# A two-layer vision transformer on one core: reordered embedding, and a layer-0 projection that begins on three of five token tiles

## The chip, the core and the metric

The kernel runs on one NeuronCore of a Trainium2 chip. The core has TensorE (PE in the rows; its weight loads are PEld), VectorE (DVE), ScalarE (ACT) and GpSimd (POOL), and the queue of SyncE (SP), which here issues most DMAs. The metric is the device time of one launch in microseconds, lower is better. All engines run their own instruction stream in order; they wait for one another through semaphores that the kernel sets and waits for by hand.

## What is computed

Sixteen images of 3x96x96 are cut into 36 patches of 768 values each. Each patch is layer-normed, projected to 256 values and normed again, and a class token is put ahead of the 36, so there are 16 x 37 = 592 tokens. Two transformer layers follow, each an attention block and an eight-expert block with one expert per token.

```python
h = _L0_tok_ref(x, Wp, bp, ln1_g, ln1_b, ln2_g, ln2_b)     # norm, project, norm
h = jnp.concatenate([broadcast(cls_tok), h], axis=1)       # 37 tokens per image
h = h + _L0_attn_ref(_layernorm(h), ...)                   # rotary q and k, causal softmax
h = h + _L0_ffn_ref(_layernorm(h), ...)                    # 8 experts, relu
h = h + _L1_attn_ref(_layernorm(h), ...)                   # weights rounded to -1, 0, 1
h = h + _L1_ffn_ref(_layernorm(h), ...)                    # 8 experts, silu gate
```

## The kernel before, in words

The 592 tokens lie in five tiles of 128 rows (the last is partly padding). The stage that the change touches is the first sixth of the run: embedding, and the layer-0 query, key and value projection.

**Embedding, VectorE.** `embed_vector` goes through the list `EMBED_STAGES`, which is the order of VectorE's work. "patch" takes statistics of a tile of raw patches, "patch_norm" norms it (L387), "y" adds the bias row to a tile that TensorE has projected and takes statistics (L397, L372, L374, L375), "h" norms that and adds the class-token row (L405, L406, L409) and takes statistics again, and "x" norms the result (L415). Between statistics and the norm that uses them GpSimd raises the variance to the power -0.5 (L429), one tile at a time, in the same order (`EMBED_POWERS`). Before, all five "patch_norm" come first; then the order is y(i), x(i-1), h(i) for each tile.

**Embedding, TensorE.** `turn(i)` transposes a normed patch tile (L468), ScalarE copies it out of PSUM (L457), and `embed(i)` multiplies it by the weights (L478, 12 matmul records). A bias row is six matmuls (L497) against `ln1b_s`, a broadcast of the first norm's bias that ScalarE writes first (L454). `row_constants(i)` (L486) puts the class-token row or the second bias into PSUM banks 6 and 7. Then each normed tile x(i) is transposed (L522, `turn_tensor`) and copied to `xT` by ScalarE (L528).

**Projection.** `project_tensor` computes units: v, q and k for two halves of 296 tokens (each unit L586, four matmul records), and eight units "t" that transpose v per pair of images (L580). ScalarE reads every unit out of PSUM. Before, it starts when all five tiles are in `xT`, and the units take the eight PSUM banks in turn. For the rotary step each q or k unit is copied row-swapped by two DMAs on SP's queue (L609, 16 in all), multiplied on VectorE (`rotate_vector`, L617 and L618), added on GpSimd (L639), and spread over heads there (L809, L811) for the scores matmuls.

**SP's queue** carries, in this order, the inputs, a zero fill of two DRAM buffers (L319), the first three experts' weights (L1052, six DMAs of 1 MB), and then the swaps.

**Layer-1 weights** are rounded to -1, 0, 1 on VectorE in three passes of four instructions (L1324, L1327, L1330) just ahead of the layer-0 rotation. VectorE also adds the output bias to h (L421) there.

The attention that follows (from L545 at the end of `project_tensor` on) is a loop over pairs of images.

## Time and profile before

| | |
|---|---|
| median of 3 runs | 400.12 us (399.53 to 401.8) |
| profiled execution, time | 399.5 us |
| its span | 397.5 us, 2.0 us less |
| TensorE busy | 353.9 us, 89% of the span |
| VectorE busy | 202.0 us, 51% |
| ScalarE busy | 129.6 us, 33% |
| GpSimd busy | 78.3 us, 20% |
| mean granted clock of TensorE | 0.923 of full speed |

All times in rows are counted from the start of the span. The chain of waits lists the pieces of work that ended last, in order of time: start, length, engine and tile. The timeline lists instructions in order of time; in brackets stand the idle time of the engine before one and what ended it. Windows give the busy time of each engine in a stretch and the granted clock of TensorE (PEclk), where 1.00 is 2.4 GHz and 0.50 is 1.2 GHz.

### The profile page before, as it was taken

The page shows a single profiled execution, that of the slowest core. Times are in us where ns is not written, and L with a number is a line of the kernel's source. Part 1 is how long each engine was busy: PE and PEld are TensorE (multiplying, and loading weights), DVE is VectorE, ACT ScalarE, POOL GpSimd, SP SyncE. Part 2 cuts the span into 40 slices and gives each one's busy share as a digit, 9 for nine tenths or more (in the row PEclk, how much of TensorE's full clock was granted, in tenths as well). Part 3 has the DMA queues.
Part 4 walks back from the last instruction along what each step waited for, and adds up shares of the span by engine and source line. Part 5 has one row for each costly group of instructions (what it writes and reads, how often), then busy time and mean ns, then how long its engine had stood idle before and what let it go on. Part 6 is the DMA issues. An engine that isn't in the chain of part 4 may idle for free.

```text
span 397.5 us, 8324 instructions
## 1 busy us (share of the span) xinstructions
PE 353.9 (89%) x3185; PEld 298.9 (75%) x3185; DVE 202.0 (51%) x584; ACT 129.6 (33%) x301; POOL 78.3 (20%) x118
## 2 busy tenths in 40 slices
PE   7699599799789999999488999877699999999994
PEld 5586386577678999998356677645499999999993
DVE  5658844986745032112865587776732242232334
ACT  2414173675012534422035477122111111112220
POOL 1212118730113201004213440011140000000041
PEclk9699599999956999999979999957699999999999
DMA  7999811000792493262790000590034888708823
GB/s 270 258 350 415 345 60 64 2 0 2 246 406 71 144 357 99 78 222 84 265 397 2 2 0 0 209 418 10 2 112 142 307 311 317 315 28 342 320 61 96
DMA packets 20742, 70.85 MB, mean 178 GB/s; under 512 B 4386, under 2 KB 13172, under 8 KB 15716
## 3 DMA queue, kind: packets, MB, share of 16 engines
q1 hardware_dynamic: 19028, 65.81, 44.6%
q0 software_dynamic: 1680, 4.59, 3.3%
q8 instruction: 21, 0.34, 0.4%
q14 instruction: 13, 0.11, 0.1%
HBM read 61.62 MB, written 7.56 MB: 174 GB/s over the span
## 4 chain that ended last, share of the span: by engine, by line
PE 60%; DVE 24%; ACT 4%; DMA 4%; issue 3%; POOL 3%; SPq 1%; DVEq 0%; POOLq 0%; ACTq 0%
PE psum L1142 21%; PE psum L1151 14%; PE psum L586 4%; PE psum L1121 3%; DVE srec L773 3%; PE psum L545 2%; DVE sc L767 2%; DVE smax L763 2%; PE psum L580 2%; PE psum L911 2%; DMA wp_s<-Wp 2%; PE psum L697 2%; POOL rstd L1485 1%; PE psum L478 1%; PE psum L497 1%
## 5 line engine op out<-in xcount | busy, mean ns | idle before, releaser
L1142 PEld LDWEIGHTS psum<-xwT,arena 128*128 128x128 f32 x736 | 84.3, 192 | 1.1 <-issue 0.5
L1142 PE MATMUL psum<-xwT,arena 128*128 128x128 f32 x736 | 84.7, 275 | 0.1
L1151 PE MATMUL psum<-arena,prob 128*128 128x256 f32 x272 | 61.5, 379 | 0.0
L1151 PEld LDWEIGHTS psum<-arena,prob 128*128 128x128 f32 x272 | 50.4, 190 | 6.1
L545 PE MATMUL psum<-causal_b,identb 128*128 128x296 bf16 x286 | 50.4, 327 | 2.5 <-DVE arena L632 0.9
L1285 ACT ACTIVATE act_a<-psum 128x128 f32<-128x128 f32 x72 | 20.0, 278 | 84.9 <-PE psum L1142 84.3
L1211 DVE TENSOR_TENSOR prob<-psum,act_a 128x128 f32<-128x128 f32 x72 | 21.0, 292 | 43.9 <-ACT act_a L1285 43.9
L545 PEld LDWEIGHTS psum<-causal_b,identb 128*128 128x128 bf16 x286 | 29.3, 110 | 16.3 <-DMA xd_z<-slots_out,slot_gi 1.3
L1278 ACT ACTIVATE prob<-psum,par_s 128x128 f32<-128x128 f32 x64 | 23.6, 368 | 38.8 <-PE psum L1142 34.4
L1036 POOL DMA_DIRECT2D slots_out<-zw x15 | 8.3, 552 | 128.8 <-DVE zw L1222 83.2
L773 DVE RECIPROCAL srec<-psum 128x148 f32<-128x148 f32 x16 | 17.3, 1080 | 9.5 <-PE psum L713 9.4
L1485 POOL TENSOR_TENSOR rstd<-veps,cst 128x5 f32<-128x5 f32 x6 | 7.1, 1179 | 76.3 <-DVE veps L340 37.8
L811 POOL TENSOR_TENSOR arena<-arena,cst 128x296 f32<-128x296 f32 x32 | 21.3, 687 | 0.0
L697 PE MATMUL psum<-cst,prob 128*74 128x128 f32 x128 | 17.0, 276 | 3.7 <-ACT prob L844 3.6
L851 ACT ACTIVATE arena<-psum 74x1024 f32<-74x1024 f32 x16 | 16.3, 1022 | 9.9 <-PE psum L697 9.9
L710 PEld LDWEIGHTS psum<-arena 74*32 74x32 f32 x512 | 16.5, 109 | 3.3 <-issue 3.3
L697 PEld LDWEIGHTS psum<-cst,prob 128*74 128x74 f32 x128 | 13.0, 116 | 7.3 <-ACT prob L844 6.3
L710 PE MATMUL psum<-arena 74*32 74x37 f32 x512 | 18.4, 200 | 0.0
L713 PE MATMUL psum<-arena,cst 74*32 74x74 f32 x256 | 17.9, 226 | 0.0
L763 DVE TENSOR_REDUCE smax<-psum 128x16 f32<-128x592 f32 x16 | 12.4, 773 | 10.7 <-PE psum L683 8.3
L1202 DVE TENSOR_SCALAR xwT<-psum,par_s 128x128 f32<-128x128 f32 x16 | 5.8, 406 | 21.3 <-PE psum L1129 15.6
L429 POOL TENSOR_TENSOR rstd<-veps,cst 128x1 f32<-128x1 f32 x15 | 10.0, 668 | 33.2 <-DVE veps L375 33.2
(217 smaller groups left out, 530.0 us busy)
## 6 DMA issues: line engine op xcount, KB each, us to landing
arena<-w SPq DMA_DIRECT2D x28, 1024.0 KB, 10.4
arena<-w SPq DMA_DIRECT2D x10, 2048.0 KB, 8.4
arena<-xp SPq DMA_DIRECT2D x5, 384.0 KB, 6.6
xw<-slots_in SPq DMA_DIRECT2D x15, 128.0 KB, 4.2
slots_out<-zw POOLq DMA_DIRECT2D x15, 128.0 KB, 6.8
slots_in<-zero SPq DMA_DIRECT2D x1, 1792.0 KB, 11.3
slots_out<-zero SPq DMA_DIRECT2D x1, 1792.0 KB, 15.2
arena<-arena SPq DMA_DIRECT2D x16, 74.0 KB, 1.9
```

Of the source, the lines that this page charges most:

```text
L545: nc.tensor.matmul(bank(b)[:, 0:8 * SEQ], identb[:], causal_b[:], start=True, stop=True)
L697: last = nc.tensor.transpose(bank(4 + g // 4, PW)[:, (g % 4) * P:(g % 4 + 1) * P], prob[:, buf, 2 * g:2 * g + 2, :].rearrange("p a k -> p ...
L710: nc.tensor.matmul(dst[row:row + 32, c * PW + j * SEQ:c * PW + (j + 1) * SEQ], vM[:, buf, j, c * P + row:c * P + row + 32], pT[:, buf, g, ...
L713: last = nc.tensor.matmul(dst[row:row + 32, (DC + c) * PW:(DC + c + 1) * PW], table("head2", PW)[:, 0:2 * HD], pT[:, buf, g, :].rearrange( ...
L763: nc.vector.reduce_max(smax[:, buf], heads(scores_psum(buf)), AX.X).then_inc(s("smax"), 1)
L773: nc.vector.reciprocal(srec[:], bank(6 + buf)[:, DC * PW:2 * DC * PW]).then_inc(s("srec"), 1)
L811: last = nc.gpsimd.tensor_tensor(kM[:, buf, c, :, :, :], kr[:, c, bass.ds(p * PW, PW)].rearrange("p (j o k) -> p j o k", o=1, k=SEQ).to_br ...
L1142: last = nc.tensor.matmul(bank(1 + f % 4)[:, part * WIN:(part + 1) * WIN], w1v[:, k, part * FF + f * P:part * FF + (f + 1) * P], rows[:, k ...
L1151: last = nc.tensor.matmul(bank(into)[:, 0:D], hid[:, f, :], w2v[:, f, :], start=(f == 0), stop=(f == FC - 1))
L1211: nc.vector.tensor_tensor(hid[:, f, :], bank(1 + f % 4)[:, WIN:2 * WIN], act_a[:, f % 2, :], ALU.mult).then_inc(s("hid_ready" + L), 1)
L1278: last = nc.scalar.activation(hid[:, f, :], src, ACT.Relu, bias=par_s[:, gains, 2 * DC + f:2 * DC + f + 1])
L1285: nc.scalar.activation(act_a[:, f % 2, :], src, ACT.Silu).then_inc(s("act_ready" + L), 1)
```

## The change

Six edits go together.

1. `EMBED_STAGES` is a new order: the bias row and y(0) come before the last "patch_norm", and h runs one tile later than y, so that the order is y(i+1), x(i-1), h(i). The difference x minus mean of "h" goes to a part of `sc` and no longer to `xd`.
2. The bias row's matmuls take `ln1_s` itself, broadcast in the operand, in place of the copy that ScalarE wrote. On TensorE they stand right behind the first `turn`, and `embed(1)` and `turn(3)` come ahead of the row constants.
3. The units of the layer-0 projection are reordered: v, q and k of the first half run when three tiles are in `xT`; tiles 3 and 4 are turned between them and the first four "t" units. The units use six PSUM banks, since the row constants still hold the other two.
4. The mean of the layer-1 weights is read out ahead of x(4); the three rounding passes go to layer 0's expert loop, one each behind experts 3, 4 and 5.
5. The bias add on h goes behind the first rotation.
6. On SP's queue the swaps come ahead of the zero fill and of the first experts' weights.

```diff
-        EMBED_STAGES = ([("patch", 0), ("patch", 1), ("patch_norm", 0), ("patch", 2), ("patch_norm", 1), ("patch", 3),
...
+        EMBED_STAGES = [("patch", 0), ("patch", 1), ("patch_norm", 0), ("patch", 2), ("patch_norm", 1), ("patch", 3), ("patch_norm", 2),
...
+            def centred(i):
+                return sc[:, i % 2, 0, 0:D]
...
-            for i in range(TILES):
-                if i == 1:
-
-                    for c in range(PC):
-                        nc.scalar.activation(ln1b_s[:, c, :], ident, ACT.Identity, scale=0.0,
-                                             bias=ln1_s[:, 1, c:c + 1]).then_inc(s("ln1b_ready"), 1)
...
+        def turn_embedded_tensor(pe, i):
+            pe.wait_ge(s("x_normed"), i + 1)
+            for c in range(DC):
+                last = nc.tensor.transpose(bank(turned_bank(i))[:, c * P:(c + 1) * P], x[:, i, c * P:(c + 1) * P], ident)
+            last.then_inc(s("turned_ps"), 1)
...
+            for c in range(PC):
+                last = nc.tensor.matmul(psum[:, 7, 0:D], ln1_s[:, 1, c:c + 1].to_broadcast([P, P]), wp_s[:, c, :], start=(c == 0), stop=(c == PC - 1))
...
-            units = values + queries_keys(0) + by_key + queries_keys(1)
+            if layer == 0:
+                units = values[0:2] + queries_keys(0) + by_key[0:4] + values[2:4] + by_key[4:8] + queries_keys(1)
...
+            banks = 6 if layer == 0 else 8
...
+                    if layer == 0 and n == 0:
+                        pe.wait_ge(s("turned"), 3)
+                    if layer == 0 and n == 4:
+                        pe.wait_ge(s("y_read"), TILES)
                     if layer == 0 and n == 5:
                         pe.wait_ge(s("wmean_ready"), 1)
+                    if layer == 0 and n == 6:
+                        turn_embedded_tensor(pe, 3)
+                        turn_embedded_tensor(pe, 4)
+                    if layer == 0 and n == 10:
+                        pe.wait_ge(s("turned"), TILES)
...
                     rotate_vector(dve, 0)
+                    residual_bias_vector(dve, do)
...
+                    if e >= 3 and layer == 0:
+                        quant_weights_vector(dve, do, e - 3)
...
             loads(sp)
+            attn0[4](sp)
+            zeros_sync(sp)
             moe0[4](sp)
-            attn0[4](sp)
```

**VectorE, behind the last patch statistics.** First before, then with the change; L387/L389 norm a patch tile, L397/L400 are "y", L405/L408 the first instruction of "h".

```order
L387 TENSOR_SCALAR arena<-arena,mv,rstd 128x768 [waits rstd_ready] x2
L394 TENSOR_TENSOR bp_s<-psum,bp_s 128x256 [waits bias_ps,in_rows]
L397 TENSOR_TENSOR x<-psum,bp_s 128x256 [waits y_ps,bias_row]
L372 BN_STATS stats<-x 128x6 [waits y_read]
L374 BN_AGGR mv<-stats 128x2 [waits dve_own]
L375 TENSOR_SCALAR veps<-mv 128x1 [waits dve_own]
L405 TENSOR_TENSOR rstd<-rstd,cst 128x1 [waits rstd_ready,in_const]
```

```order
L389 TENSOR_SCALAR arena<-arena,mv,rstd 128x768 [waits rstd_ready]
L394 TENSOR_TENSOR bp_s<-psum,bp_s 128x256 [waits bias_ps,in_rows]
L400 TENSOR_TENSOR x<-psum,bp_s 128x256 [waits y_ps,bias_row]
L374 BN_STATS stats<-x 128x6 [waits y_read]
L376 BN_AGGR mv<-stats 128x2 [waits dve_own]
L377 TENSOR_SCALAR veps<-mv 128x1 [waits dve_own]
L389 TENSOR_SCALAR arena<-arena,mv,rstd 128x768 [waits rstd_ready]
L400 TENSOR_TENSOR x<-psum,bp_s 128x256 [waits y_ps]
```

The bias row and y(0) moved ahead of the last patch norm, and y(1) moved ahead of the first "h", which before waited for GpSimd's power of the y just done.

**TensorE, turning the normed tiles and projecting.** First before, then with the change; L522/L469 turn a tile (two instructions each), L586/L617 are v, q and k units (two instructions each), L580/L611 the "t" units (four each).

```order
L522 MATMUL psum<-cst,x 128x128 [waits x_normed]
...
L586 MATMUL psum<-xT,wa_s 128x296 [waits identb_ready,in_attn0,turned]
L586 MATMUL psum<-xT,wa_s 128x296 x9
L586 MATMUL psum<-xT,wa_s 128x296 [waits wmean_ready]
L586 MATMUL psum<-xT,wa_s 128x296 x5
L580 MATMUL psum<-cst,xd_z 74x128 [waits v_read_a0]
L580 MATMUL psum<-cst,xd_z 74x128 x3
```

```order
L617 MATMUL psum<-xT,wa_s 128x296 [waits turned,identb_ready,in_attn0]
L617 MATMUL psum<-xT,wa_s 128x296 x7
L617 MATMUL psum<-xT,wa_s 128x296 [waits y_read]
L617 MATMUL psum<-xT,wa_s 128x296
L617 MATMUL psum<-xT,wa_s 128x296 [waits wmean_ready]
L617 MATMUL psum<-xT,wa_s 128x296
L469 MATMUL psum<-cst,x 128x128 [waits x_normed,v_read_a0]
L469 MATMUL psum<-cst,x 128x128
L469 MATMUL psum<-cst,x 128x128 [waits x_normed]
L469 MATMUL psum<-cst,x 128x128
L611 MATMUL psum<-cst,xd_z 74x128 [waits v_read_a0]
L611 MATMUL psum<-cst,xd_z 74x128 x3
```

Six units now stand ahead of the turning of tiles 3 and 4, and the `wmean_ready` wait is at the sixth of them, before x(4) is needed.

**SP's queue behind the last input.** First before, then with the change; L609/L640 are the swaps, L319 the zero fill, L1052/L1087 the experts' weights.

```order
L314 DMA router_s<-router 128x16
L315 DMA routerb_s<-router_b 128x8
L319 DMA slots_in<-zero 128x14x256 [waits zeros]
L319 DMA slots_out<-zero 128x14x256
L1052 DMA arena<-w_0 128x2048 x6
L609 DMA arena<-arena 64x296 [waits qk_read_a0]
L609 DMA arena<-arena 64x296
```

```order
L314 DMA routerb_s<-router_b 128x8
L640 DMA arena<-arena 64x296 [waits qk_read_a0]
...
L640 DMA arena<-arena 64x296 [waits rotated,qk_read_a0]
L640 DMA arena<-arena 64x296
L319 DMA slots_in<-zero 128x14x256 [waits zeros]
L319 DMA slots_out<-zero 128x14x256
L1087 DMA arena<-w_0 128x2048 x6
```

The zero fill and the six weight loads moved behind the last swap.

## Rows read from the trace of the kernel before

**Rows 1.** Chain of waits, first 66 us: start us, length us, engine, tile, line.

```profile
2.73 6.17 DMA wp_s<-Wp
...
14.21 5.46 PE psum L497 x12
19.67 2.75 PE psum L478 x12
22.42 0.66 PE psum L468 x6
23.07 1.06 PE psum L486 x4
...
43.77 0.42 DVE x L415
...
44.23 0.70 PE psum L522 x2
...
45.40 10.79 PE psum L586 x32
56.19 3.49 PE psum L580 x32
59.68 4.00 PE psum L586 x16
...
64.27 1.43 PE psum L545 x10
```

**Rows 2.** Timeline, VectorE: end of the patch stage, one tile in the middle.

```profile
15.39 0.67 DVE L387 TENSOR_SCALAR arena<-arena,mv,rstd 128x768 f32<-128x768 f32 x1
...
35.00 0.41 DVE L397 TENSOR_TENSOR x<-psum,bp_s 128x256 f32<-128x256 f32 x1
...
36.20 0.40 DVE L415 TENSOR_SCALAR x<-h,mv,rstd 128x256 f32<-128x256 f32 x1
...
37.03 0.16 DVE L405 TENSOR_TENSOR rstd<-rstd,cst 128x1 f32<-128x1 f32 x1 [0.43 <-POOL rstd L429]
...
39.02 0.41 DVE L397 TENSOR_TENSOR x<-psum,bp_s 128x256 f32<-128x256 f32 x1
```

**Rows 3.** Timeline, TensorE: the second patch tile turned, the last tile embedded.

```profile
12.04 0.87 PE L468 MATMUL psum<-cst,arena 128*128 128x128 f32 x6 [2.86 <-DVE arena L387]
...
34.79 2.86 PE L478 MATMUL psum<-arena 128*128 128x256 f32 x12
```

**Rows 4.** Windows of 1 us: stretch, length, busy of five engines, PEclk, DMA share, GB/s.

```profile
13.00:14.00 1.00, 0.00 (x0) 0.00 (x0) 0.95 (x4) 1.00 (x5) 0.48 (x1) 0.52 0.97 293
...
40.00:41.00 1.00, 0.33 (x2) 0.28 (x2) 0.58 (x3) 0.00 (x0) 0.62 (x1) 0.68 0.99 418
...
50.00:51.00 1.00, 1.00 (x4) 0.77 (x3) 0.97 (x4) 0.51 (x1) 0.00 (x0) 0.70 0.00 0
```

**Rows 5.** Timeline: first swap issue, last rotation of the first half, first spread.

```profile
53.77 12.42 SPq L609 DMA_DIRECT2D arena<-arena  x16
...
61.63 0.47 DVE L617 TENSOR_TENSOR arena<-arena,cst 128x296 f32<-128x296 f32 x1 [1.27 <-DMA arena<-arena]
...
63.70 1.33 POOL L811 TENSOR_TENSOR arena<-arena,cst 128x296 f32<-128x296 f32 x2
```

**Rows 6.** Timeline, VectorE: work that is moved, and a gap in the expert loop.

```profile
44.28 1.77 DVE L421 TENSOR_TENSOR h<-h,bo_s 128x256 f32<-128x256 f32 x5
...
46.88 1.67 DVE L1324 TENSOR_SCALAR wa_s<-wa_s,wscale 128x512 f32<-128x512 f32 x4
...
160.94 0.73 DVE L1202 TENSOR_SCALAR xwT<-psum,par_s 128x128 f32<-128x128 f32 x2 [3.37 <-PE psum L1129]
```

**Rows 7.** DMA view, 0 to 110 us: queue; then issues with size, us to landing.

```profile
q8 instruction: 5, 0.08, 0.3%
...
arena<-arena SPq DMA_DIRECT2D x16, 74.0 KB, 1.9
...
ba_s<-ba SPq DMA_DIRECT2D x1, 3.0 KB, 9.9
```

More of the change, by code:

```diff
@@ L492, in embed_tensor @@
             turn(0)
+            pe.wait_ge(s("in_embed"), 32)
+            for c in range(PC):
+                last = nc.tensor.matmul(psum[:, 7, 0:D], ln1_s[:, 1, c:c + 1].to_broadcast([P, P]), wp_s[:, c, :], start=(c == 0), stop=(c == PC - 1))
+            last.then_inc(s("bias_ps"), 1)
             turn(1)
-            pe.wait_ge(s("in_embed"), 32)
-            pe.wait_ge(s("ln1b_ready"), PC)
-            for c in range(PC):
-                last = nc.tensor.matmul(psum[:, 7, 0:D], ln1b_s[:, c, :], wp_s[:, c, :], start=(c == 0), stop=(c == PC - 1))
-            last.then_inc(s("bias_ps"), 1)
             embed(0)
             turn(2)
+            embed(1)
+            turn(3)
             pe.wait_ge(s("in_const"), 32)
@@ L505, in embed_tensor @@
             row_constants(1)
-            for i in range(1, TILES):
-                embed(i)
-                if i + 2 < TILES:
-                    turn(i + 2)
-                if i >= 2:
-                    row_constants(i)
+            embed(2)
+            turn(4)
+            row_constants(2)
+            embed(3)
+            row_constants(3)
+            embed(4)
+            row_constants(4)
             quant_weights_tensor(pe)
-            turn_tensor(pe, x, 0, 0)
+            for i in range(3):
+                turn_embedded_tensor(pe, i)
         def turn_tensor(pe, src, normed, turned):
@@ L1318, in weight_scales_vector, with quant_weights_vector @@
             do(nc.vector.tensor_scalar(qk_scale[:], qk_scale[:], SCALE, None, ALU.mult))
-        def quant_weights_vector(dve, do):
-            ab = wa1_s
+        def quant_weights_vector(dve, do, part):
             for g in range(4):
-                step = do.post(nc.vector.tensor_scalar(ab[:, :, g, :], wa1_s[:, :, g, :], wscale[:, g:g + 1], HALF_EVEN, ALU.mult, ALU.add))
-            do.until(step)
-            for g in range(4):
-                step = do.post(nc.vector.tensor_scalar(ab[:, :, g, :], ab[:, :, g, :], HALF_EVEN, 1.0, ALU.subtract, ALU.min))
-            do.until(step)
-            for g in range(4):
-                nc.vector.tensor_scalar(wq1_s[:, :, g, :], ab[:, :, g, :], -1.0, None, ALU.max).then_inc(s("wq1_ready"), 1)
+                if part == 0:
+                    step = do.post(nc.vector.tensor_scalar(wa1_s[:, :, g, :], wa1_s[:, :, g, :], wscale[:, g:g + 1], HALF_EVEN, ALU.mult, ALU.add))
+                elif part == 1:
+                    step = do.post(nc.vector.tensor_scalar(wa1_s[:, :, g, :], wa1_s[:, :, g, :], HALF_EVEN, 1.0, ALU.subtract, ALU.min))
+                else:
+                    step = do.post(nc.vector.tensor_scalar(wq1_s[:, :, g, :], wa1_s[:, :, g, :], -1.0, None, ALU.max))
+            do.until(step)
+            if part == 2:
+                dve.sem_inc(s("wq1_ready"), 1)
         def quant_weights_tensor(pe):
@@ L1504, in _ @@
             embed_scalar(act, do)
-            quant_weights_scalar(act)
-            turn_scalar(act, xT, 0)
+            for i in range(3):
+                turn_embedded_scalar(act, i)
             attn0[3](act)
@@ L1520, in _ @@
             embed_tensor(pe)
-            pe.wait_ge(s("turned"), TILES)
             pe.wait_ge(s("in_attn0"), 64)
```

55 lines of the change are left out of this document (35 added, 20 removed).

## The prediction

> **What bounds the kernel now.** I read the chain of waits first, for the stretch that the change touches. It ends at 64.27, where TensorE's warm-up for the scores begins (L545); all that follows starts from there, so what the change is worth is how much earlier that point comes. Four things stand in that chain [rows 1]. The bias-row matmuls take 5.46 us (14.21 to 19.67), at half clock. From then, after two more pieces of TensorE, VectorE norms tiles one by one until 44.19. From 44.23 the last tile is turned. From 45.40 to 63.68 TensorE projects: eight units in 10.79 us, eight "t" units in 3.49, four units in 4.00. The windows say why the first eight cost 1.35 us each and the last four 1.00: the granted clock fell from 1.00 to 0.50 in the window from 40 and rose in that from 50 [rows 4], since TensorE had little to do while VectorE finished its tiles.
>
> VectorE's pace is in the timeline [rows 2]: y takes 1.20 us (35.00 to 36.20), x 0.40, then 0.43 of waiting for GpSimd's power, then h 1.99 (37.03 to 39.02), 4.02 per tile.
>
> **The change part by part.**
>
> *Bias row early.* ScalarE's six broadcasts leave the path. The matmuls need Wp, landed at 8.90 [rows 1], and the first turn; so they can run from about 9, and at full clock take half of 5.46, 2.73 us, ending near 11.9, before the second patch tile is normed and turned at 12.04 [rows 3]. In the kernel before TensorE was empty there, and the clock fell in the window from 13 [rows 4]; now the gap is filled, so I take full clock through to the end of the embedding. The broadcast stationary operand is in no row. I take it at the price of an ordinary one; the bounds are no effect and twice the matmul time, 2.7 us, and only what exceeds 0.1 us would delay the second turn. A gain has no reason, since as many columns pass.
>
> *TensorE's embedding.* With turn 0.66, embed 2.75, row constants 0.53 for one tile [rows 1]: turn(1) 12.04 to 12.7, embed(0) to 15.45, turn(2) 16.1, embed(1) 18.85, turn(3) 19.5, two constants 20.6, embed(2) 23.3, turn(4) 24.0, constant 24.5, embed(3) 27.25, constant 27.8, embed(4) 30.5, constant 31.0.
>
> *VectorE's embedding.* The fourth patch norm ends at 16.06 [rows 2]. Bias row 0.42 and y(0) 1.20 end at 17.7, the last patch norm (0.67) at 18.4. y(1) waits for embed(1) and ends at 20.15, h(0) at 22.15. y(2) waits for embed(2) and ends at 24.6, x(0) at 25.0, h(1) at 27.0; y(3) waits for embed(3) and ends at 28.55, x(1) 28.95, h(2) 30.95, y(4) 32.15, x(2) 32.55, h(3) 34.55, h(4) 36.55, x(3) 36.95, the weights' mean (0.2, as the small L405 [rows 2]) 37.15, x(4) after GpSimd's power 37.65. The power wait of 0.43 per tile is gone, as the power of y(i+1) runs beside x(i-1) and h(i). x(4) ends at 37.65 against 44.19: 6.5 us earlier.
>
> *Projection early.* It now needs x(2), not x(4). x to first projection matmul is 45.40 - 43.77 = 1.63 us [rows 1]; x(2) starts at 32.15, so the projection starts at 33.8, 11.6 us before 45.40. At full clock its length is: six units 6.0 (39.8), two turns 0.7 (40.5; x(4) is there by 37.65), four "t" 1.75 (42.2), two v units 2.0 (44.2), a new wait of TensorE for ScalarE to read them, four "t" 1.75, four units 4.0, and 0.59 for the last read (63.68 to 64.27). The new wait is bounded by 0.59, one such read, and 1.2, two; I take 0.9, as the first of the two is read beside the second. Sum 17.7, end at 51.5. The unit that waits for the weights' mean starts at 38.8, the mean is there at 37.15: 1.65 us of cover, and all of TensorE's queue stands behind that wait if it is lost. Six banks in place of eight make each unit wait for the one six earlier, which ScalarE has read by then. So 64.27 - 51.5 = **12.8 us** at full clock.
>
> *The clock.* Between the last embed (30.5) and the projection (33.8) TensorE has only constants and three turns. In the kernel before the clock fell in the window from 40, the last embed having ended at 37.65 [rows 3, 4], about 2.7 us before; here the pause is 3.3 us. So a fall near 33.5 is as likely as not. The bounds are 0 and what the kernel before paid, 10.79 - 8.0 = 2.8 us; I take the middle, **1.4 us lost**, because the matmuls are dense from the start here.
>
> *The swaps.* They must not be later than TensorE. From the first issue at 53.77 to the end of the first spread at 65.03 [rows 5] is 11.3 us, SP's 16 issues of 0.78 us being its pace. The first q unit ends at 36.8, is read by 37.4, so the spread is done at 48.7, 2.8 us before TensorE wants it at 51.5. If the clock falls, both move together.
>
> *Moved work at nothing.* The bias add on h (1.77 [rows 6]) goes behind the rotation, which ends near 46.5 (11.3 less 2.2 us of GpSimd's spread after 37.4); it ends at 48.3, and the scores come at 53: 4.7 us of cover. The rounding passes (1.67 and less [rows 6]) go behind experts 3 to 5, where VectorE waits 3.37 us for TensorE [rows 6]; 1.7 us of cover each. They cost nothing before either, since VectorE waited for swaps. The zero fill and six weight loads, 2 x 1.8 MB and 6 x 1 MB, go behind the last swap, at about 53.5; at 418 GB/s [rows 4] that is 24 us, to 78. The expert loop's gap at 160.94 [rows 6] is behind its fourth expert; 12.8 us earlier and with experts of under 10 us the loop begins past 105, so the cover is over 25 us.
>
> *Sum.* 399.5 - 12.8 + 1.4 = 388.1 us for the profiled execution, which stands 0.6 below the median; so **388.7** for a median.
>
> **The rivals.**
>
> *The clock falls at 13 as before.* Then the bias row or the embeds run at half clock until it rises again, which took 5.46 us of dense matmuls here: 2.7 us lost ahead of y(1), and everything behind moves by it: 391.4. For it: the fall in the window from 13 [rows 4]. Against: TensorE did nothing then, and has 2.7 us of matmuls now.
>
> *VectorE stays the bound,* so that the change does not do what it says: the mean of the weights and x(3) come so late that the sixth unit, and all behind it, waits. It decides once VectorE slips by 1.65 us; at the worst the projection starts in effect with x(4), 37.25 + 1.63 = 38.9, 6.5 us before 45.40, and with the clock low again gains nothing more: 393.6. Against: no step of VectorE is longer than before.
>
> *The projection stays at half clock.* Its new waits thin TensorE's stream. All 16.2 us of its matmuls doubled cost 16.2, so 387.3 + 16.2 = 403.5, less some 2 that its waits hide, 401.5: no change. It needs a stretch at half clock of 25 us; in the kernel before the clock rose within 5.2 us of the projection's start [rows 1, 4]. The Trainium skill, "TensorE: Matmul & The Clock Gate", section "What's actually happening", calls the throttled state the default, which activity releases; by that rule a stream with waits in it may stay slow. The trace agrees with the release; no row shows a dense stream kept slow.
>
> *Slower: the loop's code arrives late.* Attention's loop ran beside an idle DMA side; now 24 us of bulk run beside it. Instruction code comes by DMA too, five packets on one such queue up to 110 us [rows 7]. A 74 KB swap lands in 1.9 us with idle queues, 3 KB took 9.9 behind the inputs [rows 7]: up to 8 us more for a fetch. It decides from two exposed fetches on: 388.7 + 16 = 404.7. Against: fetches can be issued well ahead, and the kernel before shows none of its waits there put down to code. The Trainium skill, "Runtime: NRT & Kernel Launch", section "Instruction fetch mechanics", says that a taken branch out of the loaded pages makes a stall for a fetch; no row here shows such a stall.
>
> **How the numbers follow.** The forecast 0.78; the fall at 13, 0.07; VectorE's bound 0.07; half clock throughout 0.04; late code 0.04. The forecast's own range is 386 (no clock loss, a little more of VectorE's time) to 391 (2.8 us lost). The range to 393.5 takes in the first rival and most of the second; the low end, 385.5, is 12.8 without a loss from 399.5, and 1.2 for small waits that I count twice. A measurement here can tell 0.5%, 2 us: faster is the forecast and two rivals, 0.92; the same 0.04; slower 0.04.
>
> **What would show it.** Right: the bias matmuls ending near 12 at full clock; the tile pitch on VectorE near 3.6 with no wait for GpSimd; x(4) near 37.7; the first projection matmul near 34, and L545's warm-up near 52 to 53; the rest of the trace shifted by the same amount; no idle time of TensorE behind experts 3 to 5. Wrong: TensorE waiting for the weights' mean or the swaps; a granted clock of 0.50 past 40; new waits in attention's loop between 53 and 80.

## The result, and the profile after

The changed kernel takes 384.76 us (median of 4 runs, 384.46 to 388.86) beside 400.96 us for the kernel before on the same chip; the ratio is 0.9617, with a 95% interval of 0.9539 to 0.9695. The forecast was 388.7 with a range from 385.5: the direction is right, and this median lies 0.7 us below the range. The same kernel, run again in two later sets, gave 385.69 and 386.06 us, inside it. The profiled execution took 384.6 us with a span of 382.8 (399.5 and 397.5 before), at a mean granted clock of 0.951 (0.923).

| point in the profiled execution | before, us | after, us | earlier by |
|---|---|---|---|
| bias-row matmuls end | 19.67 | 11.79 | 7.88 |
| first projection matmul | 45.40 | 33.15 | 12.25 |
| warm-up ahead of the scores (L545, now L563): matmuls whose results are not used | 64.27 | 50.99 | 13.28 |
| norm of x behind attention starts (L343) | 107.63 | 95.71 | 11.92 |
| first expert's first matmul (L1142, now L1177) | 128.19 | 112.33 | 15.86 |
| norm of x behind the experts starts | 195.49 | 180.43 | 15.06 |
| end of the span | 397.5 | 382.8 | 14.7 |

The gain of the stage that was changed is the third line. What is below it was not forecast: 1.4 us lost in the attention loop, 3.9 won in the routing, 1.2 lost from there to the end. The chain of waits of the kernel after, with start, length, engine, tile and line, answers to [rows 1]:

```profile
9.20 2.59 PE psum L510 x12
...
12.55 2.59 PE psum L493 x12
...
31.77 0.33 DVE x L418
32.15 0.45 PE psum L469 x2
...
33.15 6.22 PE psum L617 x24
39.37 0.44 PE psum L469 x4
39.81 1.75 PE psum L611 x16
41.55 2.01 PE psum L617 x8
43.59 0.76 ACT xd_z L686
...
44.49 1.91 PE psum L611 x16
46.40 4.00 PE psum L617 x16
...
50.99 1.43 PE psum L563 x10
```

The bias row is now a piece of 2.59 us right behind the first turn, and TensorE runs without a break into the embeddings. VectorE holds the chain from 26.99, when the fourth tile has been embedded, to the norm of the third tile, which ends at 32.10; that is 5.1 us, against 17.2 before (26.96 to 44.19). The projection has one wait in it, for ScalarE to read a v unit (43.59), 0.94 us with the issue behind it.

VectorE's timeline after, which answers to [rows 2] (in brackets the idle time ahead and who ended it):

```profile
18.43 0.42 DVE L400 TENSOR_TENSOR x<-psum,bp_s 128x256 f32<-128x256 f32 x1 [0.49 <-PE psum L493]
...
22.92 0.42 DVE L400 TENSOR_TENSOR x<-psum,bp_s 128x256 f32<-128x256 f32 x1 [1.22 <-PE psum L493]
...
26.99 0.42 DVE L400 TENSOR_TENSOR x<-psum,bp_s 128x256 f32<-128x256 f32 x1 [0.48 <-PE psum L493]
...
36.80 0.41 DVE L418 TENSOR_SCALAR x<-h,mv,rstd 128x256 f32<-128x256 f32 x1 [0.37 <-POOL rstd L433]
```

VectorE now waits for TensorE ahead of three of its five tiles; up to the fourth tile TensorE bounds the embedding, and from there VectorE. The distance from one y to the next is 4.49, 4.07 and 3.50 us, not the even 3.6 that the prediction looks for. The swaps, which answer to [rows 5] (SP's issues, then the first rotation on VectorE):

```profile
36.95 15.96 SPq L640 DMA_DIRECT2D arena<-arena  x16
52.96 0.59 SPq L319 DMA_DIRECT2D slots_in<-zero  x1
...
39.57 0.47 DVE L648 TENSOR_TENSOR arena<-arena,cst 128x296 f32<-128x296 f32 x1 [1.89 <-DMA arena<-arena]
```

The first spread on GpSimd (L846) ends at 48.03, 4.3 us ahead of the first scores matmul at 52.35.

The 1.4 us that attention lost are in the windows of the kernel after (stretch, length, busy time of five engines with instruction counts, granted clock, DMA share, GB/s):

```profile
62.00:64.00 2.00, 0.20 (x2) 0.21 (x3) 1.77 (x3) 0.95 (x2) 1.63 (x4) 1.00 1.11 333
64.00:66.00 2.00, 2.00 (x52) 1.81 (x52) 1.77 (x3) 1.56 (x3) 1.72 (x4) 0.86 1.03 421
66.00:68.00 2.00, 2.00 (x33) 1.27 (x31) 1.38 (x3) 1.49 (x3) 0.00 (x0) 0.50 1.00 414
```

TensorE waits 1.84 us there for ScalarE (L879), which stands behind VectorE's second rotation, and then the clock falls to 0.50. The kernel before has the same wait at 77.04 (1.87 us), and its clock stayed at 1.00. The bulk of zero fill and weights fills the DMA engines at the same time (share 1.00 to 1.11), but no engine waits for it, and none of the idle time there is put down to code. That the bulk is not what costs the 1.4 us is shown by a third profile of the same kernel, in the last experiment.

### The profile page after: what moved, and what is told of

Read it like the earlier page. It is cut to its first block, busy times and chain, and to the rows that moved or that the text cites. A ratio compares the mean times of both kernels' runs of the same rounds, so it can differ in the third digit from the quotient of the medians.

```text
span 382.8 us, 8320 instructions
## 1 busy us (share of the span) xinstructions
PE 345.1 (90%) x3185; PEld 292.4 (76%) x3185; DVE 203.3 (53%) x584; ACT 127.6 (33%) x295; POOL 79.7 (21%) x118
## 4 chain that ended last, share of the span: by engine, by line
PE 64%; DVE 20%; DMA 5%; ACT 3%; issue 3%; POOL 2%; DVEq 0%; POOLq 0%; SPq 0%; ACTq 0%
PE psum L1177 21%; PE psum L1186 14%; PE psum L563 4%; PE psum L617 4%; PE psum L493 3%; PE psum L1156 3%; PE psum L731 2%; DMA xd_z<-slots_out,slot_gi 2%; DVE srec L807 2%; PE psum L611 2%; PE psum L747 2%; DVE sc L801 2%; PE psum L744 2%; DVE smax L797 2%; PE psum L946 1%
## 5 line engine op out<-in xcount | busy, mean ns | idle before, releaser
L1177 PEld LDWEIGHTS psum<-xwT,arena 128*128 128x128 f32 x736 | 84.3, 192 | 1.1 <-issue 0.5
L1177 PE MATMUL psum<-xwT,arena 128*128 128x128 f32 x736 | 84.7, 275 | 0.1
L563 PE MATMUL psum<-causal_b,identb 128*128 128x296 bf16 x286 | 49.3, 321 | 3.6 <-DMA xd_z<-slots_out,slot_gi 2.1
L563 PEld LDWEIGHTS psum<-causal_b,identb 128*128 128x128 bf16 x286 | 28.8, 109 | 16.5 <-DMA xd_z<-slots_out,slot_gi 2.5
L846 POOL TENSOR_TENSOR arena<-arena,cst 128x296 f32<-128x296 f32 x32 | 21.7, 698 | 0.0
L731 PE MATMUL psum<-cst,prob 128*74 128x128 f32 x128 | 17.2, 278 | 3.7 <-ACT prob L879 3.6
L797 DVE TENSOR_REDUCE smax<-psum 128x16 f32<-128x592 f32 x16 | 12.4, 773 | 11.8 <-PE psum L717 9.7
L747 PE MATMUL psum<-arena,cst 74*32 74x74 f32 x256 | 18.3, 229 | 0.0
L747 PEld LDWEIGHTS psum<-arena,cst 74*32 74x32 f32 x256 | 15.2, 111 | 0.0
```

The lines of the kernel that those rows point to most:

```text
L563: nc.tensor.matmul(bank(b)[:, 0:8 * SEQ], identb[:], causal_b[:], start=True, stop=True)
L731: last = nc.tensor.transpose(bank(4 + g // 4, PW)[:, (g % 4) * P:(g % 4 + 1) * P], prob[:, buf, 2 * g:2 * g + 2, :].rearrange("p a k -> p ...
L747: last = nc.tensor.matmul(dst[row:row + 32, (DC + c) * PW:(DC + c + 1) * PW], table("head2", PW)[:, 0:2 * HD], pT[:, buf, g, :].rearrange( ...
L797: nc.vector.reduce_max(smax[:, buf], heads(scores_psum(buf)), AX.X).then_inc(s("smax"), 1)
L846: last = nc.gpsimd.tensor_tensor(kM[:, buf, c, :, :, :], kr[:, c, bass.ds(p * PW, PW)].rearrange("p (j o k) -> p j o k", o=1, k=SEQ).to_br ...
L1177: last = nc.tensor.matmul(bank(1 + f % 4)[:, part * WIN:(part + 1) * WIN], w1v[:, k, part * FF + f * P:part * FF + (f + 1) * P], rows[:, k ...
```

## Experiments

"Unchanged" stands for the changed kernel without a further edit. The line numbers in a kernel of this section may differ by a few from those of the kernel after. In four profiled executions the inputs came late; the weights Wp landed after 10.3 us, and not near 9. Where the early bias row waits for them this costs about 3 us; it is no part of any edit, and is named where it matters.

### The unchanged kernel once more

> The changed kernel once more, unchanged. Theory A (the change ends the projection 13.3 us earlier, by order of work alone): the warm-up ahead of the scores (L563) starts at 51.0 +- 0.3 again, and what the total varies by lies behind it, in stretches at half clock. Theory B (part of the 13.3 is luck with TensorE's clock in the embedding or the projection): it starts at 51.0 in one run and at 52.5 to 54 in another. Total 384 to 389 by both.

Measured: 385.69 us (385.1 to 387.88), ratio 0.9627 (0.9576 to 0.9677). From the first embedding on (12.39 and 12.43) the two executions are alike to 0.05 us up to the projection, and then the clock falls in one of them. TensorE's timeline and the window at 33 us of this run, then the same window of the first run:

```profile
33.20 7.86 PE L617 MATMUL psum<-xT,wa_s 128*128 128x296 f32 x24 [0.56 <-ACT xT L474]
```

```profile
33.00:34.00 1.00, 0.80 (x2) 0.68 (x3) 0.90 (x4) 0.05 (x1) 0.00 (x0) 0.56 0.00 0
```

```profile
33.00:34.00 1.00, 0.85 (x4) 0.70 (x5) 0.90 (x5) 0.01 (x1) 0.00 (x0) 1.00 0.00 0
```

The same 24 matmuls take 7.86 us and not 6.22, and the warm-up ahead of the scores starts at 52.68, 1.69 later. So the clock term of the forecast (1.4, as likely as not) is real and about of the size given; the first run did not pay it. This is theory B: part of the first 13.28 was luck with the clock, and one trace does not show what it does in the next execution.

### The half-stage overlap taken out

All five tiles are turned before the first unit, as in the kernel before; the rest is the change.

```diff
-            for i in range(3):
+            for i in range(TILES):
                 turn_embedded_tensor(pe, i)
...
-                        pe.wait_ge(s("turned"), 3)
+                        pe.wait_ge(s("turned"), TILES)
...
-                    if layer == 0 and n == 6:
-                        turn_embedded_tensor(pe, 3)
-                        turn_embedded_tensor(pe, 4)
```

> The changed kernel, but all five tiles are turned before the first projection unit. Theory A: the projection starts with tile 4, at about 38.3 in place of 33.15, less the two turns that no longer stand inside it: L563 at 55.5 to 56, total 389 to 390. If the clock falls in that pause, 2 to 3 us more. Rival (the embedding's new order alone brings the gain, since swaps and ScalarE set the projection's end): L563 within 1 us of 51.0, total within 1.5 of 384.8.

Measured: 391.93 us (389.67 to 393.72), ratio 0.976 (0.9701 to 0.9819), 6.2 us more than the unchanged kernel of the same set. TensorE's timeline, and a window:

```profile
36.61 0.69 PE L469 MATMUL psum<-cst,x 128*128 128x128 f32 x2 [3.83 <-DVE x L418]
...
38.72 9.06 PE L614 MATMUL psum<-xT,wa_s 128*128 128x296 f32 x24 [0.56 <-ACT xT L474]
```

```profile
40.00:44.00 4.00, 4.00 (x10) 2.75 (x9) 0.00 (x0) 1.51 (x2) 0.00 (x0) 0.50 0.00 0
```

The projection starts 5.57 us later than at 33.15, as expected, but the first 24 matmuls also take 2.84 us more, since TensorE idles for 3.83 us and the clock falls to 0.50. The warm-up is at 58.96, not at 55.5 to 56. The overlap is worth the wait that it removes and the clock that the wait would have cost.

### The old bias row put back

ScalarE's six broadcasts are back, and the bias matmuls stand behind the second turn.

```diff
+                if i == 1:
+                    for c in range(PC):
+                        nc.scalar.activation(ln1b_s[:, c, :], ident, ACT.Identity, scale=0.0,
+                                             bias=ln1_s[:, 1, c:c + 1]).then_inc(s("ln1b_ready"), 1)
...
             turn(0)
+            turn(1)
...
-            turn(1)
```

> The changed kernel, but the bias row is made as before: ScalarE writes the six broadcasts, and TensorE's six matmuls stand behind the second turn. Theory A: the matmuls start at 14.2 and run at half clock to 19.7 as before, embed(0) ends near 22.4 and not at 15.1, and all of TensorE's embedding moves by 7.3; L563 near 58, total near 392. Rival (VectorE is the bound of the embedding and hides this): L563 within 2 us of 51.0.

Measured: 392.37 us (389.38 to 395.3), ratio 0.9757 (0.9704 to 0.9811), 6.7 us more than unchanged. Its profiled execution was its longest, 395.3, with late inputs. TensorE's timeline:

```profile
13.78 1.54 PE L488 MATMUL psum<-cst,arena 128*128 128x128 f32 x6 [4.88 <-DVE arena L390]
15.96 5.46 PE L517 MATMUL psum<-wp_s,arena 128*128 128x256 f32 x12 [0.64 <-ACT arena L456]
```

The bias row takes 5.46 us at half clock again, as in [rows 1]. The warm-up is at 61.78. From the 52.68 of the unchanged run, which had a like fall at the projection (7.90 us here, 7.86 there), that is 9.1; 2.0 of it are the second patch tile, turned at 13.78 and not at 11.78 since its input came late. So 7.1, with 7.0 expected.

### The early bias row alone

The other way round: the kernel before with this one part.

```diff
-                if i == 1:
-
-                    for c in range(PC):
-                        nc.scalar.activation(ln1b_s[:, c, :], ident, ACT.Identity, scale=0.0,
-                                             bias=ln1_s[:, 1, c:c + 1]).then_inc(s("ln1b_ready"), 1)
...
             turn(0)
-            turn(1)
             pe.wait_ge(s("in_embed"), 32)
-            pe.wait_ge(s("ln1b_ready"), PC)
...
+            turn(1)
             embed(0)
```

> The kernel before with one part of the change alone: the bias row's matmuls read the two-column operand directly, without ScalarE's six broadcasts, and stand behind the first turn. Theory A (this part moves the start of the embedding's chain on VectorE, and the rest follows): y(0) starts near 17.2 in place of 22.8, the first projection matmul near 39.9 in place of 45.4, the warm-up ahead of the scores near 58.7 in place of 64.3, so 5.6 us less, 394 to 396. Theory B (the parts of the change need each other: the swaps still stand behind the 10 MB of zero fill and weights in SP's queue, whose last bytes land near 48, and the clock falls in the longer wait of TensorE): the gain at the warm-up is under 4 us, 397 or more.

Measured: 395.08 us (391.13 to 396.28), ratio 0.9829 (0.9769 to 0.9889) to 400.82. TensorE's timeline:

```profile
40.37 10.95 PE L580 MATMUL psum<-xT,wa_s 128*128 128x296 f32 x32 [0.47 <-ACT xT L522]
...
59.40 1.43 PE L539 MATMUL psum<-causal_b,identb 128*128 128x296 bf16 x10 [0.60 <-ACT arena L651]
```

The warm-up comes 4.87 us earlier than at 64.27, theory A, though 0.7 short of its 5.6: Wp landed at 9.2 here, and the projection starts at 40.37 and not at 39.9. The clock's fall in the wait for VectorE is still there (10.95 us for 32 matmuls, as 10.79 in [rows 1]), since this part removes no wait ahead of the projection.

### The old place of the swaps in SP's queue

Zero fill and weights ahead of the swaps; the rest is the change.

```diff
             loads(sp)
-            attn0[4](sp)
             zeros_sync(sp)
             moe0[4](sp)
+            attn0[4](sp)
```

> The changed kernel, but with the zero fill and the six weight loads ahead of the swaps on SP's queue. Theory A: 9.9 MB then lie between 19.4 and about 46 us, the swaps asked for from 37.4 on land only behind them, near 47, and the first spread is done at 52 to 53 in place of 48 to 49: the scores come up to 2 us later, total 385 to 387. Rival (the swaps have so much cover that their place is worth nothing): 384.8 +- 0.8. Second rival (attention's loop is slowed by the bulk beside it, 1.3 us): the loop gives 1.3 back, total 384 to 385.

Measured: 391.07 us (388.76 to 391.84), ratio 0.974 (0.9687 to 0.9793), 5.4 more than unchanged and more than any theory had. The chain of waits, then GpSimd's and TensorE's wait in the timeline:

```profile
40.13 0.55 SPq L640
...
40.72 8.63 DMA arena<-arena
...
49.44 0.47 DVE arena L648
```

```profile
50.43 0.90 POOL L670 TENSOR_TENSOR arena<-arena 128x296 f32<-128x296 f32 x1 [10.50 <-DVE arena L649]
...
57.56 0.42 PE L563 MATMUL psum<-causal_b,identb 128*128 128x296 bf16 x2 [2.22 <-POOL arena L846]
```

A swap of 74 KB takes 8.63 us behind the bulk, against 1.9 in [rows 7]. TensorE waits 2.22 us for the spread, and the scores start at 57.92 in place of 52.35. In this execution Wp came late, so TensorE itself was 3.2 us late (warm-up at 54.16). That the swap's landing at 49.35 is set by the bulk, and that with timely inputs the wait would have been some 5 us, is inferred; the difference of the medians, 5.4, is in keeping with it. In the kernel before this edit should gain nothing, since the first swap was issued at 53.77 and the DMA engines were idle by 50 [rows 4, 5]; that was not run. It is the condition under which the earlier projection pays in full.

### The rounding passes put back

```diff
             weight_scales_vector(dve, do)
+            for part in range(3):
+                quant_weights_vector(dve, do, part)
...
-                    if e >= 3 and layer == 0:
-                        quant_weights_vector(dve, do, e - 3)
```

> The changed kernel, but the three rounding passes on VectorE go back ahead of the rotation of the queries and keys. Theory A (moving them was worth nothing; the order of SP's queue did the work): VectorE is free from about 38 and rounds to about 42.5, so the rotation starts about 3 us later than 39.6; the first spread on GpSimd then ends near 51 in place of 48.0, and the scores begin at 52.4 all the same. Time 385 to 386, within 1 of the changed kernel. Theory B (the passes behind experts 3 to 5 are in the way there, or the cover in front of the scores is smaller than the trace shows): with the passes back the expert loop runs 3 to 5 us faster, 381 to 382; or the scores wait for GpSimd and the time is 387 or more.

Measured: 385.66 us (382.38 to 387.4), ratio 0.9634 (0.9579 to 0.9688), no different from the unchanged kernel's. Inputs were late in this profile and move all of it by 3.1 us. The first spread on GpSimd (L846, 51.94 and 1.68 long) ends at 53.62; the scores start at 55.45, 1.37 us behind the warm-up at 54.08 as in the kernel after. So the cover of 4.3 us shrank to 1.8 and held. The experts follow each other every 7.25 us with the passes in the loop and without. Theory A.

### The old place of h on VectorE

```diff
-... ("bias", 0), ("y", 0), ("patch_norm", 4), ("y", 1), ("h", 0), ("y", 2), ("x", 0), ("h", 1), ("y", 3), ...
+... ("bias", 0), ("y", 0), ("patch_norm", 4), ("h", 0), ("y", 1), ("x", 0), ("h", 1), ("y", 2), ("x", 1), ...
```

> The changed kernel, but VectorE keeps the order of the kernel before for h: h(i) stands directly behind x(i-1), ahead of y(i+1), and not one step later. Theory A (TensorE's embedding sets the pace, and h one step later only holds x(2) back): y(3) starts at 27.0 as before, x(2) ends near 28.6 in place of 32.1, so the turn of the third tile no longer waits and the first projection matmul starts near 32.7 in place of 33.2; the warm-up ahead of the scores at 50.5 where the clock holds. Time 384.5 to 385.5, 0.5 less than the changed kernel. Theory B (the later h is what takes GpSimd's power wait away, and VectorE sets the pace): 0.43 us per tile come back, x(2) ends 1 us or more later, the projection starts at 34 or later and the time is 386.5 or more.

Measured: 386.06 us (384.33 to 386.54), ratio 0.966 (0.9617 to 0.9703); the 0.5 us expected is below what this tells. TensorE's timeline shows it:

```profile
31.10 0.85 PE L469 MATMUL psum<-cst,x 128*128 128x128 f32 x6
32.63 6.22 PE L617 MATMUL psum<-xT,wa_s 128*128 128x296 f32 x24 [0.68 <-ACT xT L474]
```

The third tile is turned without a wait, the projection starts at 32.63 and the warm-up at 50.47, as theory A had them. GpSimd's power waits are back, 0.43 to 0.66 us ahead of each h and of x(4), and yet the projection starts 0.5 us earlier (in a second profile with this order, in the last experiment, at 32.84). So the late h gains nothing; it costs about half a microsecond.

### The waits ahead of the projection filled

Four warm-up matmuls go ahead of the turn of the third tile and five ahead of the first projection matmul.

```diff
+            pe.wait_ge(s("identb_ready"), 1)
             for i in range(3):
+                if i == 2:
+                    keep_warm(pe, 3, 4)
                 turn_embedded_tensor(pe, i)
+            keep_warm(pe, 3, 5)
```

> The changed kernel with nine more warm-up matmuls on TensorE (0.13 us each) in its two waits ahead of the projection, at 31.9 and 32.6: four ahead of the turn of the third tile, five ahead of the first projection matmul. Theory A (in one profiled execution of the changed kernel the granted clock fell at 33.2 and the first 24 projection matmuls took 7.86 us, in another it did not and they took 6.22; it is the thin stretch of TensorE ahead of them that decides): with the waits filled they take 6.2 to 6.3, the warm-up ahead of the scores starts at 51.0 to 51.3, and the median is 0 to 1 us below the changed kernel's, 384 to 385.5. Theory B (the fall has another cause, or comes with the small row constants at 30 already): it falls all the same, 7.8 us, and the time is the changed kernel's or above it by the added matmuls' 0.3.

Measured: 388.57 us (385.65 to 391.3), ratio 0.9709 (0.9658 to 0.9761). The 24 matmuls took 6.22 us and the warm-up was at 51.27, but the first run had 6.22 without the fill, so this does not show that the fill is what held the clock. The profiled execution is the longest of its four, with the clock low from 65 to 72 and from 98 to 115; no row ties that to nine matmuls at 32. The median misses theory A's 384 to 385.5 and lies 2.5 to 2.9 us above the unchanged kernel's in the other sets, with intervals that just overlap. Inconclusive for the clock; as an edit it gains nothing.

### Warm-up matmuls around the routing

43 more in the waits of layer 0's routing: first in the changed kernel, then in the kernel before, with the same edit.

```diff
-            keep_warm(pe, 6, WARM_MATMULS)
+            keep_warm(pe, 6, WARM_MATMULS + 14)
             turn_tensor(pe, x, 1, 1)
...
                 last.then_inc(s("logits" + L), 1)
+                if layer == 0:
+                    keep_warm(pe, 4, 11)
...
-                keep_warm(pe, 4, WARM_MATMULS)
+                keep_warm(pe, 4, WARM_MATMULS + (18 if layer == 0 else 0))
```

> The changed kernel with 43 more warm-up matmuls around the routing of layer 0 (14 ahead of the turn of x, 11 behind the logits, 18 behind the ranks), where TensorE waits for VectorE and its clock falls. Theory A (the routing's length is set by how long the clock stays low there: 16.6 us from the start of x's norm to the first expert in one execution of the changed kernel, 18.9 in another, 20.7 in the kernel before): with the waits filled it takes 15.5 to 16.5 and the time is 383 to 384.5. Theory B (the stretch is bound by VectorE's and the gather's waits, and the clock only follows): the length stays 16.6 to 19 and the time 385 to 386, or more where an added matmul stands in the way.

> The kernel before with the 43 more warm-up matmuls around the routing of layer 0 and nothing else. Theory A (of what the change gained, some 4 us came between the norm of x behind attention and the first expert, where the kernel before took 20.7 us and the changed one 16.6, and that is the clock and no part of the change): with the waits filled the kernel before takes 16 to 16.5 there, and the time is 395 to 397.5, 3 to 5 us less. Theory B (the stretch is bound by VectorE and the gather): it stays above 19 and the time within 1 us of before.

Measured: in the changed kernel 385.3 us (383.13 to 386.2), ratio 0.9659 (0.9621 to 0.9698), no gain that can be told. In the kernel before 398.7 us (395.83 to 399.44), ratio 0.9944 (0.9913 to 0.9974), 2.1 us less. From the norm of x to the first expert the kernel before takes 20.56 us without and 16.58 with the fill; the kernel after 16.62, 18.85 and 17.97 in three executions, and 16.31 with the fill. In the changed kernel the length is theory A's and the time theory B's; in the kernel before the length is theory A's and the time lies between the two theories. Windows of the kernel before, then of the same with the fill, then of the kernel after:

```profile
112.00:116.00 4.00, 2.35 (x12) 2.26 (x11) 1.41 (x8) 0.21 (x1) 0.00 (x0) 0.50 1.01 426
116.00:120.00 4.00, 3.86 (x17) 2.71 (x18) 3.59 (x22) 1.10 (x3) 1.17 (x1) 0.50 0.80 324
```

```profile
112.00:116.00 4.00, 4.00 (x26) 3.08 (x25) 3.48 (x22) 0.46 (x2) 1.17 (x1) 0.73 1.01 426
116.00:120.00 4.00, 4.00 (x33) 3.19 (x32) 3.62 (x21) 1.65 (x5) 0.00 (x0) 1.00 0.57 212
```

```profile
100.00:104.00 4.00, 2.21 (x11) 1.73 (x12) 3.26 (x20) 0.21 (x1) 0.30 (x1) 0.50 1.01 426
104.00:108.00 4.00, 3.07 (x15) 1.81 (x14) 3.62 (x19) 2.10 (x5) 0.87 (x1) 0.70 0.60 232
```

So the 3.9 us that the routing won in the first comparison need none of the change's edits; they are the clock, and in other executions of the changed kernel they are 1.7 and 2.6. Over all profiles the stretch took from 16.62 to 20.67 us where it was not filled (eleven profiles; the old place of h has 20.63, as much as the kernel before) and from 16.31 to 16.58 where it was (three). The kernel before does not keep all of its 4.0 us: at the norm of x behind the experts 2.3 are left (from norm to norm 85.52 us with the fill, 87.86 without), and 2.1 in the medians. About half of what goes has a row: TensorE waits longer for the gather behind the experts, 1.76 us against 0.87 without the fill, and 2.11 in the kernel after. The rest stays open. TensorE's timeline there, kernel before without and with the fill, then kernel after:

```profile
190.25 3.19 PE L545 MATMUL psum<-causal_b,identb 128*128 128x296 bf16 x24 [0.87 <-DMA xd_z<-slots_out,slot_gi]
```

```profile
186.25 3.19 PE L545 MATMUL psum<-causal_b,identb 128*128 128x296 bf16 x24 [1.76 <-DMA xd_z<-slots_out,slot_gi]
```

```profile
175.67 3.19 PE L563 MATMUL psum<-causal_b,identb 128*128 128x296 bf16 x24 [2.11 <-DMA xd_z<-slots_out,slot_gi]
```

### Fills and the old h together, beside the unchanged kernel

The fills of layer 0 (14, 11, 14), fills in layer 1 (28 and 14 around the quantizing of x, 10, 11 and 14 around the routing), and the old place of h.

```diff
-            keep_warm(pe, 6, 3 * WARM_MATMULS // 2 if tag == "_x1" else WARM_MATMULS)
+            keep_warm(pe, 6, 3 * WARM_MATMULS // 2 + 28 if tag == "_x1" else WARM_MATMULS)
...
-            keep_warm(pe, 6, WARM_MATMULS)
+            keep_warm(pe, 6, WARM_MATMULS + 10)
             turn_tensor(pe, x, 3, 2)
```

> The changed kernel with the old place of h on VectorE and warm-up matmuls in the waits around the routing of both layers (14, 11 and 14 more in layer 0; 10, 11 and 14 in layer 1) and around the quantizing of x in layer 1 (28 and 14 more). Theory A (what is left to gain here is the clock's falls): projection from 32.7, the warm-up ahead of the scores at 50.5, routing of layer 0 in 16.3 us, of layer 1 in 14 to 15 from the start of x's norm to the first expert; 380 to 383, under the changed kernel. Theory B (the added matmuls run past the waits that they fill, or the clock falls elsewhere): 384 to 387, no better than the changed kernel.

> The changed kernel once more, unchanged, on the chip of the three others. Theory A (the clock falls in different places in different executions of one kernel, and that is worth up to 2 us either way): 384 to 387 in the median, with 382 to 389 for single executions; in the profiled one the embedding and projection take the same length but for a fall at 33. Theory B (each execution behaves like the first profiled one): all within 0.5 of 384.8.

Measured: with the fills 383.65 us (381.99 to 390.03, 6 runs), ratio 0.9575 (0.9528 to 0.9622); unchanged 386.06 us (383.22 to 388.72, 6 runs), ratio 0.9628 (0.9578 to 0.9678). The version is 2.4 us below the changed kernel, but the intervals overlap, so that it beats it is likely and not shown; the median lies between the two theories' ranges. In layer 1 a fill runs past its wait. TensorE's timeline of the version, then of the kernel with layer 0's fills alone:

```profile
266.65 6.12 PE L563 MATMUL psum<-causal_b,identb 128*128 128x296 bf16 x30
272.61 4.63 PE L1157 MATMUL psum<-xd_z,x 128*128 128x128 f32 x40
```

```profile
266.96 4.11 PE L563 MATMUL psum<-causal_b,identb 128*128 128x296 bf16 x16
271.42 4.78 PE L1158 MATMUL psum<-xd_z,x 128*128 128x128 f32 x40 [0.35 <-DVE xd_z L1023]
```

For the most part at half clock, 30 of them take 6.12 us, and the wait for VectorE behind them is gone, so now the matmuls behind them wait for the fill: 19.3 us from the norm of x to the first expert against 17.0.

The unchanged kernel's profile in this set is one with late inputs. TensorE's timeline:

```profile
10.37 4.54 PE L510 MATMUL psum<-wp_s,ln_s 128*128 128x256 f32 x12 [0.99 <-DMA wp_s<-Wp]
```

The bias row starts 1.33 us later than at 9.04 and, after that wait, runs mostly at half clock; everything behind is late by it (warm-up at 54.02, 3.03 later). This execution took 387.09 us, 2.5 more than the first, and the six runs spread from 383.22 to 388.72: theory A of the expectation, though without a fall at the projection.

This profile also settles what attention lost in the first one. TensorE has the same wait there (1.84 us, up to 66.83), the bulk runs beside it as before, and the clock stays at 1.00. Windows:

```profile
65.00:70.00 5.00, 3.17 (x82) 2.59 (x82) 4.53 (x7) 3.36 (x6) 3.41 (x7) 1.00 1.05 385
70.00:75.00 5.00, 4.91 (x112) 3.73 (x105) 4.00 (x7) 3.40 (x7) 2.79 (x6) 1.00 1.01 423
```

From the warm-up to the norm of x it takes 43.40 us, as the kernel before (43.36); the first two profiles of the changed kernel took 44.72. In the kernel before with the early bias row, where no bulk runs beside attention, it took 46.13. So the 1.4 us are the clock of an execution and no price of the bulk.

## Why the prediction was right or wrong, step by step

**The bias row** ended at 11.79 (forecast 11.9) at full clock in the first run. That the broadcast operand costs what an ordinary one does holds: 2.59 us, and 2.59 for the twelve matmuls of the same shape at 12.55, which take an ordinary one. What the step left out is that Wp's landing is not a fixed number. It read 8.90 [rows 1] as if it were; it lands after 10.3 in three of the eleven profiles that have the early row (and in that of the old row put back), and then the price of the rival of the clock falling at 13 comes by another way: the clock falls in the wait for Wp, the start is 1.3 us late and the slow row takes 1.8 more, 3.0 at the warm-up, where 2.7 was given. A chance of 0.07 was too low for that price; in the total it is not clear of what else differs between executions.

**TensorE's embedding** was at most 0.5 us off at each step (last embed forecast to end at 30.5, measured 30.3). In the chain of the kernel before, four pieces of TensorE stand between the bias row and VectorE, not two as the prediction counts; its sums do not use the count.

**VectorE's embedding** had the right times (x(2) forecast at 32.15, measured 31.69; x(4) to end at 37.65, measured 37.2) and one wrong reason. GpSimd's power wait was said to be gone because h runs later; it is gone ahead of every h and of x(0) to x(3), but up to y(3) TensorE's embeddings set the pace, and VectorE waits for them instead. With the old order the power waits are back and the projection starts 0.5 us earlier.

**The projection's length** was forecast at 17.7 and is 17.84 (33.15 to 50.99); the new wait for the v reads was 0.9 and is 0.94. With the earlier start this is the stage's gain: 12.8 forecast, 13.28 measured.

**The clock term** was mis-sized for the first comparison: 1.4 against 0, which was luck. It was right in kind: in two of the seven profiles with this order on VectorE, the half-stage overlap and no fill ahead of the projection the clock fell there, and the 24 matmuls took 7.86 and 7.90 us in place of 6.22. A fall costs 1.7 us, inside the bounds of 0 and 2.8; two in seven make that 0.5 on average, a third of the 1.4. One of the two has the old bias row, and seven profiles are too few to rule out "as likely as not".

**The swaps** were right: first spread done at 48.03 (forecast 48.7). The prediction gave their place in the queue no price. Without that edit 5.4 us are lost in the median, as the old queue shows, and the forecast 12.8 would not hold.

**Moved work at nothing** was right for the rounding and for the bulk, which runs put to the test. The bias add takes 3.47 us and not 1.77, inside its cover (it ends at 48.31, the scores start at 52.35); it was not moved back alone, nor was the bias row with y(0) ahead of the last patch norm.

**The range.** The profiled execution gained 14.9 us against 11.4 forecast. What took the first median below it is not in the changed stage: 13.28 forecast as 12.8, then the clock term of 1.4 not paid, then a net 1.4 us won behind the scores, most of it by a shorter stretch at half clock in the routing. The prediction assumed that everything behind the scores only shifts. The parts of that stretch that vary between three executions of the changed kernel (up to 2.2 us in the routing, 1.3 in attention, 2.0 from the norm of x behind the experts to the end) belonged into the range. In the two later sets the medians, 385.69 and 386.06 us, are 3.0 and 2.6 below the forecast and inside it.

**The other rivals.** VectorE as the bound: the sixth unit did not wait. Half clock throughout: in the first run the clock stayed at 1.00 in the projection, and where it fell, in the second, it was back at 1.00 by 38. Late code: attention from the first maximum (L763, L797) to the norm of x took 41.07 us before and 42.36 after, with 1.84 us of wait for ScalarE as before (1.87) and the clock's fall as the cause; no wait there is put down to code, and the third profile has neither fall nor loss with the same bulk.

The prices need not add up to the whole. Taking one part out of the change costs 6.2 (overlap), 6.7 (bias row) and 5.4 us (queue), 18.3 together, and the whole gains 15 to 16. Each of them, when missing, makes the same stage wait; but with intervals of some 2 us on each median the difference is not shown.

## What to carry to other kernels

When a stage waits for the last of several pieces, let it start on the first ones; the gain is the wait and also the clock that TensorE would have lost in it. Before counting such a gain, look at what else the stage starts: here a small transfer queued behind bulk would have taken a third of it back, so the queue's order had to change with it. And read one profile as one draw: where TensorE has stretches with little work, put the spread of the clock behind the changed stage, and of the inputs' landing ahead of it, into the range.

## What the runs showed of the hardware

The clock does not fall in the same places in two executions of one kernel. The matmuls from 12.4 to 33.2 us start at the same times to 0.05 us in two profiles; the window at 33 shows 1.00 in one and 0.56 in the other. The Trainium skill, "TensorE: Matmul & The Clock Gate", section "What's actually happening", says that activity is judged in windows that run freely, so not from the kernel's start; the two rows agree with that, and no run here shows the windows themselves.

A VectorE instruction with two inputs takes about twice as long beside GpSimd. The five bias adds took 1.77 us with GpSimd idle [rows 6] and 3.47 beside its last rotation add and its spread; the second rotation product (L649) took 0.46 with GpSimd idle and 1.08 beside its add (L670). Timeline of VectorE, then GpSimd's add, kernel after:

```profile
39.95 0.46 DVE L649 TENSOR_TENSOR arena<-arena,cst 128x296 f32<-128x296 f32 x1
...
42.46 1.08 DVE L649 TENSOR_TENSOR arena<-arena,cst 128x296 f32<-128x296 f32 x1
...
44.84 3.47 DVE L425 TENSOR_TENSOR h<-h,bo_s 128x256 f32<-128x256 f32 x5
```

```profile
42.15 1.07 POOL L670 TENSOR_TENSOR arena<-arena 128x296 f32<-128x296 f32 x1 [0.78 <-DVE arena L649]
```

The Trainium skill, "SBUF — State Buffer", section "SBUF: two separate sides", says that such an instruction and one of GpSimd that reads SBUF hold a shared port in turn, for the whole of an instruction; the rows agree: the slow product ends at 43.54, 0.3 us behind GpSimd's add.
